# Wider first transfers, exponential sums in PSUM and a reordered front in an eight-core gated cross-attention and rank-16 expert kernel

## The chip, the cores and the metric

One Trainium2 chip, all 8 cores; every core runs the same program on its own four of the 32 batches. The metric is device time in microseconds of the slowest core. Engines: TensorE (PE; its weight loads are PEld), VectorE (DVE), ScalarE (ACT), GpSimd (POOL), and SyncE (SP), which here only issues transfers.

## What is computed

```python
x = x + tanh(g_xattn) * xattn(layernorm(x), ctx, Wq, Wk, Wv, Wskip)
x = x + tanh(g_ffn)   * ffn(layernorm(x), A, B, Wr)

# xattn, per batch: x is [64, 512], ctx is [64, 128]
q, k, v = Wq @ x, Wk @ ctx, Wv @ ctx
attention = softmax(q.T @ k / 8)              # [512, 128]
out = Wskip @ x + (attention @ v.T).T

# ffn, per row of 512 values: 64 experts of rank 16, the best 16 are used
scores = x @ Wr.T
G = softmax over the top 16 scores, zero elsewhere
h = einsum('nd,krd->nkr', x, A)
out = 2 * einsum('nkr,kdr->nd', h * G, B)
```

All data is fp32. x is (32, 64, 512), ctx (32, 64, 128), A (64, 16, 512), B (64, 512, 16), Wr (64, 512).

## The kernel before

A core's four batches of 64 channels are two tiles of 128 partitions x 512 columns. The weights of the attention are block-diagonal 128x128 matrices, so one matmul serves two batches. Every engine has its own list of instructions, written out by hand with semaphores; an engine does its list strictly in order, so the order of calls in the kernel is the order on the engine.

Transfers (lines 235 to 246 on SyncE's queue, 324 to 326 on ScalarE's): qk (query and key weights), ctx, the two x tiles as halves of 256 columns (rows of 1 KB), vs (value and skip weights and the two gates), A's group 0 in two halves, wr, A's groups 1 to 3, B's groups 0 to 3.

The front. TensorE runs 28 filler matmuls (`keep_busy`, line 800), multiplies the query and key weights (804), runs 8 fillers, and ScalarE copies the product to qk_bd (390). Two products with ctx (809) follow, 14 fillers, and ScalarE's four copies put them into g_bd (397). In the meantime VectorE takes the statistics of x tile 0 (447 to 454), GpSimd the power -1/2 (269), VectorE normalizes into xn (458).

The attention. For each tile t and each block q of 128 columns: the energies (670) go into a PSUM bank, VectorE takes the negated maximum (`largest`, 462), ScalarE the exponential with a running sum (`exps`, 348, two per block), VectorE the reciprocal of the sums (474), GpSimd the division (`divide`, 284; the last block's on VectorE, 469). TensorE turns the probabilities (`turn_prob`, 695), VectorE (480) or ScalarE (355) copies them to SBUF, and TensorE multiplies them by v (`attend`, 707) on top of the skip product (`skip`, 680). The banks of tile 1's energies are partly those of tile 0 (0 and 2), and those of tile 1's skip products are 3 and 1, so `skip(1, 0)` has to wait until tile 1's first energies (bank 3) are used up.

The second norm. VectorE adds x (486, 494, 498), ScalarE and VectorE centre the result (362, 505), TensorE turns it (721), ScalarE rounds it to xft_hi (367), VectorE takes the rest as xft_lo (511). ScalarE takes squares (375), GpSimd variance and power (278, 280).

The experts. fp32 products are made of high and low halves: high x high, high x low, low x high. ScalarE rounds A and B to high halves (`high_a0` 337, `split_a` 331, `split_b` 342, and wr at 411); GpSimd subtracts them to get the low halves (`low_a0` 299, `low_a` 290, `low_b` 294, wr at 312), VectorE makes those of B's last two blocks (576). `hidden` (769, 774, 779) makes h for four groups of A; the score products (739), the top 16 on VectorE and the gates' turn (752) are placed between. Then VectorE multiplies h by the gates (564), ScalarE and VectorE make its halves (387, 570), and the output products (`project`, 647 to 649) run over eight blocks of B. For tile 0 the two column halves are interleaved: one block index j is six matmuls, and the first of them waits for `b_lo_made` to be j + 1. VectorE adds (581) and SyncE stores.

GpSimd's list, in order: constants, `deviation_x(0)`, the divisions of tile 0 with `scale_skip` and `deviation_x(1)` between, `low_a0(0)`, three divisions of tile 1, wr's low half, `low_a0(1)`, `low_a(1)`, `deviation_x1(0)`, `deviation_x1(1)` (these wait for the squares), `low_a(2)`, `low_a(3)`, `low_b(0)` to `low_b(5)`.

Of the kernel before, what the change touches and what calls it, by code (L numbers as in the profile page):

```python
# [10 lines left out]
ACT = mybir.ActivationFunctionType  # L11
AX_X = mybir.AxisListType.X

P = 128
# [6 lines left out]
def build_program(batches, C, N, M, K, RANK):  # L21
# [16 lines left out]
    ctx_d = dram("ctx", [P, TILES, M])  # L38
    qk_d = dram("qk", [P, 2 * P])
    vs_d = dram("vs", [P, 2 * P + 2])  # L40
# [20 lines left out]
    qk = sb("qk_sb", [P, 2 * P])  # L61
    wq_bd, wk_bd = (qk[:, n * P:(n + 1) * P] for n in range(2))
    vs = sb("vs_sb", [P, 2 * P + 2])
    wv_bd, ws_bd = (vs[:, n * P:(n + 1) * P] for n in range(2))
    g_both = vs[:, 2 * P:2 * P + 2]
# [14 lines left out]
    ctx = sb("ctx_sb", [P, TILES, M])  # L80

# [12 lines left out]
    prob_sum = per_tile("prob_sum", [P, CHUNKS, 2])  # L94
# [67 lines left out]
    x0_in = sems("x0_in", 2)  # L162
    x1_in = sems("x1_in", 2)
    ctx_in = sem("ctx_in")
    qk_in = sem("qk_in")
    vs_in = sem("vs_in")
    wr_in = sem("wr_in")
# [63 lines left out]
    with stack, nc.Block() as block:  # L231

        @block.sync
        def _(sp):
            sp.dma_start(qk[:], qk_d).then_inc(qk_in, 16)
            sp.dma_start(x[0][:, N // 2:N], x_d[0, :, N // 2:N]).then_inc(x0_in[1], 16)
            sp.dma_start(x[1][:, N // 2:N], x_d[1, :, N // 2:N]).then_inc(x1_in[1], 16)
# [18 lines left out]
        def _(pool):  # L256
# [45 lines left out]
            divide(0, 0)  # L302
            scale_skip()
            divide(0, 1)
            deviation_x(1)
            divide(0, 2)
            divide(0, 3)
            low_a0(0)
            for q in range(CHUNKS - 1):
                divide(1, q)  # L310
# [12 lines left out]
        def _(act):  # L323
            act.dma_start(x[0][:, 0:N // 2], x_d[0, :, 0:N // 2]).then_inc(x0_in[0], 16)
            act.dma_start(ctx[:], ctx_d).then_inc(ctx_in, 16)
            act.dma_start(x[1][:, 0:N // 2], x_d[1, :, 0:N // 2]).then_inc(x1_in[0], 16)
# [17 lines left out]
            def exps(t, q):  # L344

                act.wait_ge(max_made[t], q + 1)
                for b in range(2):
                    w = nc.scalar.activation(prob[t][:, q, b, :], ps_e[t][q][:, b * M:(b + 1) * M], ACT.Exp,  # L348
                                             bias=minus_max[t][:, q, b:b + 1], accum_out=prob_sum[t][:, q, b:b + 1])
                w.then_inc(exp_made[t], 1)  # L350
# [40 lines left out]

            act.wait_ge(zeroed, 1)
# [6 lines left out]
            exps(0, 0)  # L399
            exps(0, 1)  # L400
            act.wait_ge(vs_in, 16)
            nc.scalar.activation(tanh_g[:], g_both, ACT.Tanh).then_inc(tanh_made, 1)
            exps(0, 2)
            exps(0, 3)
            high_a0(0)
            high_a0(1)
            split_a(1)
            for q in range(CHUNKS):
                exps(1, q)
            act.wait_ge(wr_in, 16)  # L410
            nc.scalar.activation(wr_hl[:, :, 0], wr_raw[:], ACT.Copy).then_inc(wr_hi_made, 1)
            copy_pt(1, 0)
            copy_pt(1, 1)
# [26 lines left out]
        def _(dve):  # L440
            nc.vector.memset(g_bd[:], 0.0).then_inc(zeroed, 1)

            def statistics(t):

                for s in range(2):
                    dve.wait_ge((x0_in if t == 0 else x1_in)[s], 16)
# [462 lines left out]
```

## Time and profile before

| | us |
|---|---|
| runs | 54.14, 54.56, 54.63 (median 54.56) |
| the profiled execution | 54.59 |
| its slowest core's span (core 2) | 52.7 |
| the eight cores' spans | 50.3 to 52.7 |
| PE busy on core 2 | 45.3 (86%) |
| DVE, ACT, POOL busy on core 2 | 26.8, 25.7, 27.4 |
| bytes moved by core 2 | 5.84 MB |

The spans of the cores are read first, as the metric is the slowest one's. A row of a timeline gives start, duration, engine, line, operation, out<-in, shapes, the count of merged instructions, and in brackets the idle time before with what ended it. A row of the chain of waits gives start, duration and what was then on the path.

### The profile page before, as it was taken

Reading aid. Unit: us, or ns where it says so; the run is one execution under the profiler, and the core shown is the slowest. Engines: PE = TensorE matmul, PEld = TensorE weight load, DVE = VectorE, ACT = ScalarE, POOL = GpSimd, SP = SyncE. Lnnn points to the kernel's source line nnn. Section 1 sums busy time; section 2 is a strip of 40 time slices with the busy share of each in tenths; the row PEclk is TensorE's granted clock in tenths of the full one; section 3 lists DMA queues with packets and bytes.
Section 4 is the critical chain, followed back from the end, with each engine's and each line's share of the span. In section 5 each row is a group of like instructions: output and inputs, shape, how many; then the busy total and the mean of one; then the engine's idle time right before and its main releaser. Section 6 shows DMA issues by size and latency. Waiting matters only on the chain.

```text
span 52.7 us, 1184 instructions; the slowest of 8 cores (50.3 to 52.7 us)
## 1 busy us (share of the span) xinstructions
PE 45.3 (86%) x341; PEld 40.5 (77%) x341; DVE 26.8 (51%) x85; ACT 25.7 (49%) x72; POOL 27.4 (52%) x35
## 2 busy tenths in 40 slices
PE   1999899708599999994999999999999999999900
PEld 1999698504477845663799999999999999999800
DVE  0303545992435793679803899918998105012030
ACT  0192081999619954784999299525954000000000
POOL 3400040099690489994078999999999600000000
PEclk9999999999755999999999999999999999999999
DMA  0399679999999995100000000000000000410202
GB/s 0 80 293 143 126 196 289 376 331 324 299 324 330 339 324 196 37 3 0 0 0 0 0 12 0 6 0 0 0 0 0 0 0 12 145 54 27 72 0 100
DMA packets 3030, 5.84 MB, mean 111 GB/s; under 512 B 336, under 2 KB 1872, under 8 KB 3024
## 3 DMA queue, kind: packets, MB, share of 16 engines
q1 hardware_dynamic: 2592, 5.38, 33.6%
q10 hardware_dynamic: 432, 0.39, 2.4%
q8 instruction: 3, 0.05, 0.4%
q14 instruction: 3, 0.02, 0.1%
HBM read 5.24 MB, written 0.52 MB: 110 GB/s over the span
## 4 chain that ended last, share of the span: by engine, by line
PE 70%; DVE 9%; DMA 8%; issue 4%; POOL 2%; ACTq 1%; DVEq 0%; POOLq 0%
DMA ctx_sb<-ctx 8%; PE bank L670 8%; PE bank L769 8%; PE bank L779 7%; PE bank L649 7%; PE bank L647 7%; PE bank L648 7%; PE bank L774 7%; PE bank L707 4%; PE bank L695 4%; DVE minus_max L462 2%; PE bank L809 2%; DVE xf L505 2%; PE bank L739 2%; PE bank L680 2%
## 5 line engine op out<-in xcount | busy, mean ns | idle before, releaser
L647 PE MATMUL bank<-b_hi,hgt_hi 128*128 128x256 f32 x32 | 9.0, 281 | 0.0
L648 PE MATMUL bank<-b_lo,hgt_hi 128*128 128x256 f32 x32 | 9.0, 281 | 0.0
L649 PE MATMUL bank<-b_hi,hgt_lo 128*128 128x256 f32 x32 | 9.0, 281 | 0.0
L294 POOL TENSOR_TENSOR b_lo<-b_raw,b_hi 128x512 fp32r<-128x512 f32 x6 | 8.6, 1460 | 0.0
L284 POOL TENSOR_TENSOR prob_n<-prob,prob_rec 128x256 f32<-128x256 f32 x7 | 4.3, 614 | 6.2 <-DVE prob_rec L474 6.2
L290 POOL TENSOR_TENSOR a_lo<-a_raw,a_hi 128x1024 fp32r<-128x1024 f32 x3 | 7.1, 2386 | 0.0
L348 ACT ACTIVATE prob<-bank,minus_max 128x128 f32<-128x128 f32 x16 | 5.7, 370 | 2.8 <-DVE minus_max L462 2.8
L800 PE MATMUL bank<-const-bfloat16-1.0 128*128 128x128 bf16 x57 | 5.8, 279 | 1.1 <-PEq L32 1.1
L670 PE MATMUL bank<-g_bd,xn 128*128 128x256 f32 x16 | 5.6, 511 | 0.9 <-DVE xn L458 0.9
L800 PEld LDWEIGHTS bank<-const-bfloat16-1.0 128*128 128x128 bf16 x57 | 5.3, 132 | 1.2 <-issue 1.1
L648 PEld LDWEIGHTS bank<-b_lo,hgt_hi 128*128 128x128 f32 x32 | 6.0, 189 | 0.0
L649 PEld LDWEIGHTS bank<-b_hi,hgt_lo 128*128 128x128 f32 x32 | 6.0, 189 | 0.0
L647 PEld LDWEIGHTS bank<-b_hi,hgt_hi 128*128 128x128 f32 x32 | 6.0, 189 | 0.0
L581 DVE TENSOR_TENSOR result<-bank,signed_x 128x256 f32<-128x256 f32 x4 | 1.6, 425 | 7.9 <-PE bank L649 7.9
L670 PEld LDWEIGHTS bank<-g_bd,xn 128*128 128x128 f32 x16 | 3.9, 260 | 2.0 <-issue 1.2
L462 DVE TENSOR_REDUCE minus_max<-bank 128x2 f32<-128x256 f32 x8 | 3.4, 425 | 3.0 <-PE bank L670 3.0
L769 PE MATMUL bank<-xft_hi,a_hi 128*128 128x256 f32 x32 | 4.6, 285 | 0.1
L779 PE MATMUL bank<-xft_hi,a_lo 128*128 128x256 f32 x32 | 4.6, 286 | 0.0
L774 PE MATMUL bank<-xft_lo,a_hi 128*128 128x256 f32 x32 | 4.4, 281 | 0.0
L769 PEld LDWEIGHTS bank<-xft_hi,a_hi 128*128 128x128 f32 x32 | 4.1, 188 | 0.3 <-issue 0.3
L774 PEld LDWEIGHTS bank<-xft_lo,a_hi 128*128 128x128 f32 x32 | 4.1, 188 | 0.0
L779 PEld LDWEIGHTS bank<-xft_hi,a_lo 128*128 128x128 f32 x32 | 4.1, 189 | 0.0
(89 smaller groups left out, 79.7 us busy)
## 6 DMA issues: line engine op xcount, KB each, us to landing
b_raw<-b SPq DMA_DIRECT2D x4, 512.0 KB, 12.4
a_raw<-a SPq DMA_DIRECT2D x3, 512.0 KB, 9.9
a_raw<-a SPq DMA_DIRECT2D x2, 256.0 KB, 7.4
out<-result SPq DMA_DIRECT2D x4, 128.0 KB, 1.7
x_sb<-x ACTq DMA_DIRECT2D x2, 128.0 KB, 4.4
x_sb<-x SPq DMA_DIRECT2D x2, 128.0 KB, 4.9
vs_sb<-vs SPq DMA_DIRECT2D x1, 129.0 KB, 6.4
qk_sb<-qk SPq DMA_DIRECT2D x1, 128.0 KB, 2.7
```

What stands on the lines that cost most here:

```text
L290: nc.gpsimd.tensor_tensor(a_lo[:, g], a_raw[:, g], a_hi[:, g].bitcast(F32), ALU.subtract).then_inc(a_lo_made, 1)
L294: nc.gpsimd.tensor_tensor(b_lo[:, j], b_raw[:, j], b_hi[:, j].bitcast(F32), ALU.subtract).then_inc(b_lo_made, 1)
L348: w = nc.scalar.activation(prob[t][:, q, b, :], ps_e[t][q][:, b * M:(b + 1) * M], ACT.Exp, bias=minus_max[t][:, q, b:b + 1], accum_out=pro ...
L462: nc.vector.tensor_reduce(minus_max[t][:, q, :], ps_e[t][q][:, 0:2 * M].rearrange("p (b m) -> p b m", m=M), axis=AX_X, op=ALU.max, negate= ...
L647: nc.tensor.matmul(dst, hi_l, hi_r, start=start, stop=False)
L648: nc.tensor.matmul(dst, hi_l, lo_r, start=False, stop=False)
L649: return nc.tensor.matmul(dst, lo_l, hi_r, start=False, stop=stop)
L670: nc.tensor.matmul(ps_e[t][q][:, 0:2 * M], xn[t][:, q * P:(q + 1) * P], g_bd[:, t].rearrange("p b m -> p (b m)"), start=True, stop=True).t ...
L769: nc.tensor.matmul(dst, a_hi[:, g, c, own], xft_hi[:, c], start=n == 0 and c == 0, stop=False)
L774: nc.tensor.matmul(dst, a_hi[:, g, c, own], xft_lo[:, c], start=False, stop=False)
L779: w = nc.tensor.matmul(dst, a_lo[:, g, c, own], xft_hi[:, c], start=False, stop=n == 1 and c == CHUNKS - 1)
L800: nc.tensor.matmul(unused[:, 0:P], ones, ones, start=True, stop=True)
```

## The change

It changes five things. x tiles come as whole transfers of 128 rows of 2 KB on ScalarE's queue; query, key and ctx of both tiles come as one transfer `qkc` of 2 KB per partition, first on SyncE's queue; the two gates leave vs and are a transfer `g` of 8 bytes per partition, third on ScalarE's queue. The sums of the exponentials are accumulated in two spare columns of the energies' PSUM bank instead of SBUF, so what reuses such a bank now waits for the reciprocals, not for the exponentials. The tanh is taken before the copies into g_bd. The statistics of tile 1 are taken before tile 0 is normalized, tile 1 is normalized between tile 0's maxima, and its first two energies are placed ahead of tile 0's skip products, with 8 fillers in front. On ScalarE and GpSimd the pieces that split A and wr are placed elsewhere in the lists.

```diff
-    ctx_d = dram("ctx", [P, TILES, M])
-    qk_d = dram("qk", [P, 2 * P])
-    vs_d = dram("vs", [P, 2 * P + 2])
+    qkc_d = dram("qkc", [P, 2 * P + TILES * M])
+    vs_d = dram("vs", [P, 2 * P])
+    g_d = dram("g", [P, 2])
...
         @block.sync
-            sp.dma_start(qk[:], qk_d).then_inc(qk_in, 16)
-            sp.dma_start(x[0][:, N // 2:N], x_d[0, :, N // 2:N]).then_inc(x0_in[1], 16)
-            sp.dma_start(x[1][:, N // 2:N], x_d[1, :, N // 2:N]).then_inc(x1_in[1], 16)
+            sp.dma_start(qkc[:], qkc_d).then_inc(qkc_in, 16)
             sp.dma_start(vs[:], vs_d).then_inc(vs_in, 16)
...
         @block.gpsimd
             deviation_x(0)
-            divide(0, 0)
+            deviation_x(1)
             scale_skip()
-            divide(0, 1)
-            deviation_x(1)
-            divide(0, 2)
-            divide(0, 3)
+            for t in range(TILES):
+                for q in range(CHUNKS if t < TILES - 1 else CHUNKS - 1):
+                    divide(t, q)
             low_a0(0)
-            for q in range(CHUNKS - 1):
-                divide(1, q)
             pool.wait_ge(wr_hi_made, 1)
...
         @block.scalar
-            act.dma_start(x[0][:, 0:N // 2], x_d[0, :, 0:N // 2]).then_inc(x0_in[0], 16)
-            act.dma_start(ctx[:], ctx_d).then_inc(ctx_in, 16)
-            act.dma_start(x[1][:, 0:N // 2], x_d[1, :, 0:N // 2]).then_inc(x1_in[0], 16)
+            act.dma_start(x[0][:, 0:N], x_d[0]).then_inc(x_in[0], 16)
+            act.dma_start(x[1][:, 0:N], x_d[1]).then_inc(x_in[1], 16)
+            act.dma_start(g_both[:], g_d).then_inc(g_in, 16)
...
-                                             bias=minus_max[t][:, q, b:b + 1], accum_out=prob_sum[t][:, q, b:b + 1])
+                                             bias=minus_max[t][:, q, b:b + 1], accum_out=ps_e[t][q][:, 2 * M + b:2 * M + b + 1])
...
+            act.wait_ge(g_in, 16)
+            nc.scalar.activation(tanh_g[:], g_both[:], ACT.Tanh).then_inc(tanh_made, 1)
             act.wait_ge(zeroed, 1)
...
-            exps(0, 0)
-            exps(0, 1)
-            act.wait_ge(vs_in, 16)
-            nc.scalar.activation(tanh_g[:], g_both, ACT.Tanh).then_inc(tanh_made, 1)
-            exps(0, 2)
-            exps(0, 3)
+            for q in range(CHUNKS):
+                exps(0, q)
             high_a0(0)
-            high_a0(1)
-            split_a(1)
             for q in range(CHUNKS):
                 exps(1, q)
-            act.wait_ge(wr_in, 16)
-            nc.scalar.activation(wr_hl[:, :, 0], wr_raw[:], ACT.Copy).then_inc(wr_hi_made, 1)
             copy_pt(1, 0)
+            high_a0(1)
             copy_pt(1, 1)
             copy_pt(1, 2)
             center(0, 0)
             center(0, 1)
             high_xft(0, 0)
+            high_xft(0, 1)
+            act.wait_ge(wr_in, 16)
+            nc.scalar.activation(wr_hl[:, :, 0], wr_raw[:], ACT.Copy).then_inc(wr_hi_made, 1)
             center(1, 2)
-            high_xft(0, 1)
             high_xft(1, 0)
             high_xft(1, 1)
             high_xft(1, 2)
+            split_a(1)
             square(0)
             square(1)
             split_a(2)
...
         @block.vector
             def reciprocals(t, q):
                 dve.wait_ge(exp_made[t], q + 1)
-                nc.vector.reciprocal(prob_rec[t][:, q, :], prob_sum[t][:, q, :]).then_inc(rec_made[t], 1)
+                nc.vector.reciprocal(prob_rec[t][:, q, :], ps_e[t][q][:, 2 * M:2 * M + 2]).then_inc(rec_made[t], 1)
...
             statistics(0)
             mean(0)
+            statistics(1)
             normalize(0, slice(0, P))
             normalize(0, slice(P, N))
+            mean(1)
             largest(0, 0)
             largest(0, 1)
+            normalize(1)
             largest(0, 2)
+            reciprocals(0, 0)
             largest(0, 3)
-            reciprocals(0, 0)
-            statistics(1)
-            reciprocals(0, 1)
-            mean(1)
             dve.wait_ge(v_made, 1)
             dve.wait_ge(tanh_made, 1)
...
+            reciprocals(0, 1)
+            largest(1, 0)
             reciprocals(0, 2)
-            normalize(1)
+            largest(1, 1)
             reciprocals(0, 3)
-            largest(1, 0)
-            largest(1, 1)
+            copy_pt(0, 0, 0)
+            copy_pt(0, 1, 1)
             largest(1, 2)
             reciprocals(1, 0)
             largest(1, 3)
-            copy_pt(0, 0, 0)
             reciprocals(1, 1)
-            copy_pt(0, 1, 1)
+            copy_pt(0, 2, 3)
             reciprocals(1, 2)
-            copy_pt(0, 2, 3)
             reciprocals(1, 3)
...
         @block.tensor
             def energies(t, q):
                 if (t, q) in ((1, 2), (1, 3)):
-                    pe.wait_ge(exp_made[0], 1 if q == 2 else 3)
+                    pe.wait_ge(rec_made[0], 1 if q == 2 else 3)
...
             def skip(t, s):
                 if (t, s) == (1, 0):
-                    pe.wait_ge(exp_made[1], 1)
+                    pe.wait_ge(rec_made[1], 1)
...
-            pe.wait_ge(qk_in, 16)
+            pe.wait_ge(qkc_in, 16)
             nc.tensor.matmul(ps_m[:, 0:P], wk_bd, wq_bd, start=True, stop=True).then_inc(m_made, 1)
             keep_busy(8, bank[7])
             pe.wait_ge(qk_made, 1)
-            pe.wait_ge(ctx_in, 16)
...
             value(0)
             value(1)
+            keep_busy(8, bank[7])
+            for q in range(2):
+                energies(1, q)
             skip(0, 0)
             skip(0, 1)
-            for q in range(CHUNKS):
+            for q in range(2, CHUNKS):
                 energies(1, q)
...
             attend(0, 0)
+            attend(0, 1)
             turn_prob(1, 0)
-            attend(0, 1)
             turn_prob(1, 1)
```

## Rows read from the trace of the kernel before

**Rows 1.** Spans and mean granted TensorE clock of two cores.

```profile
core 2: 52.7 us, clock 0.968
core 5: 52.6 us, clock 1.000
```

**Rows 2.** Chain of waits, core 2: start us, duration us, what.

```profile
1.50 4.26 DMA ctx_sb<-ctx
...
8.53 0.39 DVE minus_max L462
...
13.81 3.61 PE bank L670 x8
...
25.33 1.25 PE bank L769 x8
```

**Rows 3.** One stretch of core 2: busy time by engine, PEclk, DMA share, GB/s.

```profile
13.80:17.40 3.60, 3.59 (x10) 2.87 (x11) 1.35 (x4) 1.91 (x10) 1.84 (x2) 0.53 0.99 325
```

**Rows 4.** Timeline of core 3, 4.3 to 23.5 us.

```profile
4.34 0.77 PE L804 MATMUL bank<-qk_sb 128*128 128x128 f32 x2
...
6.74 0.74 DVE L458 TENSOR_SCALAR xn<-x_sb,mean_var,rstd 128x128 f32<-128x128 f32 x2 [0.80 <-POOL rstd L269]
...
8.01 1.72 DVE L462 TENSOR_REDUCE minus_max<-bank 128x2 f32<-128x256 f32 x4 [0.53 <-PE bank L670]
...
13.28 1.97 PE L670 MATMUL bank<-g_bd,xn 128*128 128x256 f32 x8 [0.87 <-DVE xn L458]
...
15.08 0.60 PE L695 MATMUL bank<-ident,prob_n 128*128 128x128 f32 x4
...
16.10 0.42 DVE L480 COPY prob_t<-bank 128x256 f32<-128x256 f32 x1
...
19.40 1.19 PE L707 MATMUL bank<-prob_t,v 128*64 128x256 f32 x12
...
21.31 1.38 DVE L505 TENSOR_SCALAR xf<-signed_x,minus_x_sum 128x128 f32<-128x128 f32 x2
...
23.46 1.25 PE L769 MATMUL bank<-xft_hi,a_hi 128*128 128x256 f32 x8
```

**Rows 5.** Timeline of core 3: GpSimd's list from 20 us, first output products.

```profile
20.06 2.35 POOL L290 TENSOR_TENSOR a_lo<-a_raw,a_hi 128x1024 fp32r<-128x1024 f32 x1
...
24.62 0.23 POOL L278 TENSOR_SCALAR variance<-square_sum 128x1 f32<-128x1 f32 x1 [2.21 <-ACT squares L375]
...
26.45 4.76 POOL L290 TENSOR_TENSOR a_lo<-a_raw,a_hi 128x1024 fp32r<-128x1024 f32 x2
...
31.18 8.53 POOL L294 TENSOR_TENSOR b_lo<-b_raw,b_hi 128x512 fp32r<-128x512 f32 x6
...
36.58 0.28 PE L647 MATMUL bank<-b_hi,hgt_hi 128*128 128x256 f32 x1
...
37.29 0.28 PE L647 MATMUL bank<-b_hi,hgt_hi 128*128 128x256 f32 x1
```

**Rows 6.** Chain of waits, core 5.

```profile
4.69 0.77 PE bank L804 x2
...
9.87 0.42 DVE minus_max L462
...
25.35 1.25 PE bank L769 x8
```

**Rows 7.** The page's DMA issues, core 2: KB, us from issue to landing.

```profile
qk_sb<-qk SPq DMA_DIRECT2D x1, 128.0 KB, 2.7
```

**Rows 8.** Three stretches of core 4, columns as in rows 3.

```profile
3.50:4.00 0.50, 0.50 (x7) 0.50 (x6) 0.00 (x0) 0.45 (x2) 0.00 (x0) 1.00 1.56 314
4.00:4.50 0.50, 0.50 (x5) 0.50 (x3) 0.43 (x2) 0.00 (x0) 0.00 (x0) 1.00 0.94 21
...
9.00:12.00 3.00, 1.78 (x8) 1.20 (x8) 1.91 (x10) 3.00 (x15) 2.50 (x5) 1.00 1.10 344
```

**Rows 9.** The tile x_sb on core 2: its four transfers, issue to landing.

```profile
DMA to landing us min/median/max: 2.9/4.9/6.0
```

More of the change, by code:

```diff
@@ L58, in sems @@
         return [sem(f"{name}{n}") for n in range(count)]
-    qk = sb("qk_sb", [P, 2 * P])
-    wq_bd, wk_bd = (qk[:, n * P:(n + 1) * P] for n in range(2))
-    vs = sb("vs_sb", [P, 2 * P + 2])
+    qkc = sb("qkc_sb", [P, 2 * P + TILES * M])
+    wq_bd, wk_bd = (qkc[:, n * P:(n + 1) * P] for n in range(2))
+    ctx = [qkc[:, 2 * P + t * M:2 * P + (t + 1) * M] for t in range(TILES)]
+    vs = sb("vs_sb", [P, 2 * P])
     wv_bd, ws_bd = (vs[:, n * P:(n + 1) * P] for n in range(2))
-    g_both = vs[:, 2 * P:2 * P + 2]
+    g_both = sb("g_sb", [P, 2])
     wr_raw = sb("wr_raw", [P, CHUNKS, K])
@@ L77, in build_program @@
     qk_bd = sb("qk_bd", [P, P])
-    ctx = sb("ctx_sb", [P, TILES, M])
     x = per_tile("x_sb", [P, N + 1])
@@ L93, in build_program @@
     prob = per_tile("prob", [P, CHUNKS, 2, M])
-    prob_sum = per_tile("prob_sum", [P, CHUNKS, 2])
     prob_rec = per_tile("prob_rec", [P, CHUNKS, 2])
@@ L159, in build_program @@
     gate = [bank[5][:, K:2 * K], bank[6][:, K:2 * K]]
[L162 to L165, printed above, removed]
+    x_in = sems("x_in")
+    qkc_in = sem("qkc_in")
     vs_in = sem("vs_in")
+    g_in = sem("g_in")
     wr_in = sem("wr_in")
@@ L445, in statistics @@
                 for s in range(2):
-                    dve.wait_ge((x0_in if t == 0 else x1_in)[s], 16)
+                    if s == 0:
+                        dve.wait_ge(x_in[t], 16)
                     nc.vector.bn_stats(stats[t][:, s, :], x[t][:, s * N // 2:(s + 1) * N // 2]).then_inc(ln1_step[t], 1)
@@ L653, in value @@
                     pe.wait_ge(vs_in, 16)
-                w = nc.tensor.matmul(ps_v[:, t * P:(t + 1) * P], ctx[:, t, :], wv_bd, start=True, stop=True)
+                w = nc.tensor.matmul(ps_v[:, t * P:(t + 1) * P], ctx[t], wv_bd, start=True, stop=True)
                 if t == TILES - 1:
@@ L806, in _ @@
             pe.wait_ge(qk_made, 1)
-            pe.wait_ge(ctx_in, 16)
             for t in range(TILES):
-                nc.tensor.matmul(ps_g[t][:, 0:M], qk_bd[:], ctx[:, t, :], start=True, stop=True).then_inc(g_made[t], 1)
+                nc.tensor.matmul(ps_g[t][:, 0:M], qk_bd[:], ctx[t], start=True, stop=True).then_inc(g_made[t], 1)
             keep_busy(14, bank[7])
@@ L887 @@
     tiles, chunks, groups = batches * C // P, D // P, K * RANK // (2 * P)
-    qk = np.ascontiguousarray(np.concatenate([block_diagonal(Wq), block_diagonal(Wk)], axis=1))
-    vs = np.ascontiguousarray(np.concatenate(
-        [block_diagonal(Wv.T), block_diagonal(Ws.T),
-         np.broadcast_to(g_xattn.reshape(1, 1), (P, 1)), np.broadcast_to(g_ffn.reshape(1, 1), (P, 1))], axis=1))
+    vs = np.ascontiguousarray(np.concatenate([block_diagonal(Wv.T), block_diagonal(Ws.T)], axis=1))
+    g = np.ascontiguousarray(np.concatenate(
+        [np.broadcast_to(g_xattn.reshape(1, 1), (P, 1)), np.broadcast_to(g_ffn.reshape(1, 1), (P, 1))], axis=1))
     wr = np.ascontiguousarray(Wr.reshape(K, chunks, P).transpose(2, 1, 0))
@@ L902 @@
             "x": np.ascontiguousarray(x[own].reshape(tiles, P, N)),
-            "ctx": np.ascontiguousarray(ctx[own].reshape(tiles, P, M).transpose(1, 0, 2)),
-            "qk": qk, "vs": vs, "wr": wr, "a": a, "b": b,
+            "qkc": np.ascontiguousarray(np.concatenate(
+                [block_diagonal(Wq), block_diagonal(Wk)] + list(ctx[own].reshape(tiles, P, M)), axis=1)),
+            "vs": vs, "g": g, "wr": wr, "a": a, "b": b,
         })
```

## The prediction

> **What bounds the kernel now.** I read the cores' spans first, then the chain of waits, then single stretches in order of time, and the transfers last. The profiled execution took 54.59 us: the slowest core's span of 52.7 us and 1.9 us around it. The median of the runs shown is 54.56 us, so sums made against this execution carry over. I cut each core at two marks: M, its first row-maximum of tile 0 (line 462), and L, the first matmul of the hidden stage (line 769). From L to the end core 2 takes 52.7 - 25.33 = 27.4 us and core 5 takes 52.6 - 25.35 = 27.25 [rows 1, 2, 6]. That stretch is dense TensorE work. From M to L core 3 takes 23.46 - 8.01 = 15.45 us, core 5 15.5, core 2 16.8 [rows 2, 4, 6]. Cores 2 and 5 are slowest for different reasons. Core 5 is late: M at 9.87 against 8.01 on core 3, its first product of weights at 4.69 against 4.34 and slower from there. Core 2 loses some 1.4 us between M and L: its eight matmuls of the second tile's energies take 3.61 us against 1.97 on core 3, and there its granted clock averages 0.53 of full, so most of it is at 1.2 of the 2.4 GHz [rows 2 to 4].
>
> **The output stage and its cover.** GpSimd makes the low halves of A and B. On core 3 it starts A's third and fourth group at 26.45 (4.76 us) and six blocks of B at 31.18 (8.53 us, 1.4 each), so B's are done at 39.71. TensorE's first output product starts at 36.58, and one block index, six matmuls, takes 37.29 - 36.58 = 0.71 us. The sixth block is therefore wanted at 36.58 + 5 x 0.71 = 40.15 [rows 5]. The slack is 0.44 us. It shows in no wait, and it is the number on which this change turns.
>
> **The front.** The change sends query, key and ctx as one 256 KB transfer where TensorE first needed only the 128 KB of qk. Before, qk landed 2.7 us after its issue at about 1.1, so at 3.8, and ctx on core 2 at 1.50 + 4.26 = 5.76 [rows 2, 7]. Now the first product waits until 512 KB have come (x tile 0 and qkc side by side), as ctx did. From that product to M core 3 took 8.01 - 4.34 = 3.7 us: product, its copy, the two ctx products, 22 fillers, one energy [rows 4]. So M is landing + 3.8. Bounds: landing as early as qk gives M = 7.6, 0.9 before core 2's 8.53; landing with ctx gives 9.6, 1.05 after it. Rows of 2 KB speak for a value between: on core 4, 314 GB/s flowed until 4.0, then 21 GB/s for half a microsecond, and 344 from 9.0 on, when rows of 2 and 4 KB came [rows 8]. The hole came once about four 128 KB transfers had moved, and the first four hold 900 KB now. I take the middle: M as before. Core 5 already holds a late landing and slow fillers, so it is the fitting base. The Trainium skill, page DMA: Bandwidth & Descriptors, section Why a DMA increments its semaphore by 16 and not by 1, gives 2 KiB per partition as the least that saturates the engines before the latest generation. By it the landing would be the early one; the 344 GB/s agree, but no row has a 2 KB transfer this early.
>
> Statistics of tile 1 now stand ahead of the normalization of tile 0 on VectorE, so x tile 1 is on this path too. From that normalization to M core 3 took 8.01 - 6.74 = 1.3 us [rows 4]; two statistics of 128x256 are an estimated 0.7 more (a maximum of that size takes 0.43). M is x1's landing + 2.0. Before, the last x half landed 6.0 us after issue at about 2.0, so at 8.0 [rows 9], which would give M = 10.0. It is now second on its queue, not third, and I expect it near 6.2: hidden behind the qkc path. The tanh also moved ahead of the copies into g_bd on ScalarE and waits for a new transfer, third on its queue, of 8 bytes per partition; if that comes between 6 and 7, it costs 0.2 us or nothing.
>
> **From M to L**, times after M. The normalization of tile 1 is ready at 1.6; before, the energies that wait for it began at 13.28 - 8.01 = 5.3. TensorE ends tile 0's energies, the values and eight fillers at 2.1, does two energies of tile 1 (0.49 each, from 1.97 for four), both skip products (1.0) and the last two energies, to 5.0. The first turn of probabilities follows at once, where it stood at 15.08 - 8.01 = 7.1 [rows 4]. So far 2.1 us are won. Then a new wait takes them back. With sums in PSUM, bank 3 is free only after the reciprocal of tile 1's first block, and skip(1, 0) waits for it; on VectorE that reciprocal stands behind two copies of turned probabilities, which wait for the turn. Turn done and seen 5.6, two copies (0.42 each) 6.4, a maximum 0.43, the reciprocal, skip(1, 0) at 7.2: TensorE idles from 5.4 to 7.2. The rest is the old order (turn, skip, attend, the copy of 512 columns between), with one piece more: high_a0(1), 0.54, now stands on ScalarE between the copies of tile 1's parts. Attend ends at 12.65, against 19.40 + 1.19 - 8.01 = 12.58. In the tail, VectorE's centring took 1.38 us while GpSimd ran a 2.35 us pass [rows 4, 5]; alone on SBUF it should take 0.7. But ScalarE's split of wr (an estimated 0.4) now stands ahead of its own centring, which closes at 14.85. L comes at 15.2, against 15.45: 0.25 us won at full clock, and on core 2 1.6 if its clock holds. Writing and reading the sums in PSUM appears in no row. The nearest, maxima read from PSUM, bound it at +-0.1 us per block; half a dozen stand in the path, so +-0.6, and I take 0.
>
> **From L to the end.** ScalarE's split of A's group 1 moved from before tile 1's maxima to after the last xft_hi, ahead of the squares, and GpSimd's in-order list waits there. Before, low_a(1) ran from 20.06 for 2.35 us, which is L - 3.4, and GpSimd then idled till 24.62. Now split_a(1) starts at L + 0.4 and takes about 1.1 (half GpSimd's pace); low_a(1) runs from L + 1.5 to L + 3.85; the two variances and powers, 26.45 - 24.62 = 1.83 us, end at L + 5.7. Behind them low_a(2) starts, where it started at 26.45 - 23.46 = L + 3.0 [rows 4, 5]. The whole list is 2.7 us late. B's sixth block is done at L + 16.25 + 2.7 = L + 18.95, and TensorE wants it at L + 16.7. It stalls 2.7 - 0.44 + 0.1 for the semaphore = 2.4 us, spread over block indices 1 to 5, at GpSimd's pace instead of 0.71. The gates and A's last low halves come late too, but both were made well ahead of their use, so they cost nothing. Bounds of the stall: 1.4 if GpSimd's 4.76 + 8.53 us of passes run 8% shorter, 2.8 if split_a(1) slips 0.4.
>
> **Sum**, on core 5: 52.6 + 0 - 0.25 + 2.4 = 54.75. Core 2 comes to 52.7 - 1.6 + 2.4 = 53.5, or 54.85 with its clock low again. So 54.75, plus 1.9 around: 56.6 us, 3.8% above 54.56.
>
> **Rivals.** *The front wins it back.* The first four transfers flow without the hole, qkc lands near 4.1 on the slowest core as well, its fillers run at full clock and M comes 1.6 us earlier: 56.6 - 1.6 = 55.0. For it: the 344 GB/s, and core 5's late front. Against: twice the bytes ahead of the first product. *The clock falls in the output stage.* In the stall TensorE is busy 0.71 of each 1.4 us for some 5 us. Energies cost 3.61 against 1.97 at the lower level; some 3 us of output matmuls at it cost 1.5 more, partly hidden by the stall: 58.0. *x tile 1 or g lands late*, at 8.0 or after, as the third transfers did: M 10.0 to 10.8 on the slowest core, 57.5. The Trainium skill, page DMA: Bandwidth & Descriptors, section Specifications, says that pieces under 512 bytes are moved by read-modify-write, which would make g slow; no row here prices it. *Faster: GpSimd catches up.* If its 13.3 us of passes run 15% shorter, as spans on that engine are rough, the stall falls to 0.4, and with 0.7 us from the front the time is 53.9. It decides where the two gains together pass 2.6 us. Against: the passes run at one pace throughout the trace, 2.35 to 2.38 us per group of A.
>
> **Chances.** Forecast 0.45, front 0.17, clock 0.15, late landing 0.13, faster 0.10. A measurement of this kernel tells about 1% from no change. Faster by over 1% (below 54.0): 0.10. Within 1% (to 55.1), most of the front rival: 0.15. Slower: 0.75. The range leaves out the faster case and the upper half of the clock case: 54.7 to 58.0.
>
> **What would show it.** GpSimd's first pass over B at L + 10.4 instead of L + 7.7, and output matmuls of line 648 spaced by it: the stall. TensorE idle 1.5 us or more before tile 1's first skip product, ended by a reciprocal: the new wait. M against 8.5 on core 2, and qkc's landing: the front. If GpSimd's passes over B end before TensorE reaches the sixth block index, the forecast is wrong at its centre.

## The result, and the profile after

The changed kernel takes 60.58 us (59.87 to 60.87) where the kernel before takes 54.56: a ratio of 1.105, 95% interval 1.091 to 1.119. The forecast was 56.6, its range ended at 58.0. The profiled execution took 60.61 us, with spans of 55.1 to 58.8 us against 50.3 to 52.7. Here and below a ratio compares undisturbed executions only, while a median takes all of them, so the two can differ by some tenths of a microsecond.

In the page of the slowest core, the largest share of the chain of waits by line is that of a transfer of 1 KB:

```profile
span 58.8 us, 1195 instructions; the slowest of 8 cores (55.1 to 58.8 us)
...
DMA g_sb<-g 15%; POOL b_lo L289 11%; PE bank L661 9%; ACT b_hi L334 5%; PE bank L638 5%; PE bank L640 4%; PE bank L639 4%; PE bank L671 3%; PE bank L686 3%; PE bank L698 3%; POOLq L228 3%; POOL rstd_f L275 2%; ACT a_hi L323 2%; PE bank L712 1%; PE bank L645 1%
```

The same two marks cut each core: M, the first row-maximum of tile 0 (line 453 now), and L, the first matmul of the hidden stage (760 now). M to L and L to the end of core 3, at full clock in both kernels, and of the other cores:

| | before | predicted | after |
|---|---|---|---|
| M, mean of eight cores | 8.39 | as before | 11.72 |
| M, latest core | 9.87 | as before | 12.86 |
| M to L, core 3 | 15.45 | 15.2 | 14.66 |
| M to L, other cores | 15.4 to 16.8 | 15.2 | 14.7 to 17.0 |
| L to end | 27.25 to 27.4 | 29.65 | 29.8 to 29.9 |
| slowest span | 52.7 | 54.75 | 58.8 |

Between the slowest cores, core 2 before and core 0 after, L went from 25.33 to 28.97 (3.6 us later), and L to the end grew by 2.5: together the 6.1 us between the spans.

**The front.** Core 0's timeline, VectorE's part and then ScalarE's, which answers to [rows 4] up to its first maximum:

```profile
6.28 0.75 DVE L438 BATCH_NORM_STATS2 stats<-x_sb 128x6 f32<-128x256 f32 x2 [4.55 <-DMA x_sb<-x]
...
8.77 0.75 DVE L438 BATCH_NORM_STATS2 stats<-x_sb 128x6 f32<-128x256 f32 x2 [1.37 <-DMA x_sb<-x]
9.44 0.72 DVE L449 TENSOR_SCALAR xn<-x_sb,mean_var,rstd 128x128 f32<-128x128 f32 x2
...
12.68 0.42 DVE L453 TENSOR_REDUCE minus_max<-bank 128x2 f32<-128x256 f32 x1 [2.15 <-PE bank L661]
```

```profile
7.01 0.28 ACT L382 ACTIVATE qk_bd<-bank 128x128 f32<-128x128 f32 x1 [3.05 <-PE bank L795]
10.43 0.20 ACT L385 ACTIVATE tanh_g<-g_sb 128x2 f32<-128x2 f32 x1 [3.14 <-DMA g_sb<-g]
10.57 1.13 ACT L391 ACTIVATE g_bd<-bank 64x128 f32<-64x128 f32 x4
```

Three late things follow one another on core 0, and the last one decides. The joined block lands late, so its product's copy runs at 7.01. Tile 1 lands at 8.7, and VectorE waits for it before it normalizes tile 0. ScalarE waits 3.14 us for g, and the four copies into g_bd, without which no energy can run, are queued behind. The DMA issues of core 0 (KB each, us from issue to landing) say how late:

```profile
x_sb<-x ACTq DMA_DIRECT2D x2, 256.0 KB, 6.2
...
qkc_sb<-qkc SPq DMA_DIRECT2D x1, 256.0 KB, 5.0
...
g_sb<-g ACTq DMA_DIRECT2D x1, 1.0 KB, 8.4
```

Then the energies of tile 0 run slower than before on six of the eight cores, at about half pace on five (3.56 to 3.75 us) and in part on core 6 (2.55): TensorE's timeline of core 5, and its busy time, granted clock, DMA share and GB/s in three stretches:

```profile
10.35 3.75 PE L661 MATMUL bank<-g_bd,xn 128*128 128x256 f32 x8 [2.90 <-ACT g_bd L391]
```

```profile
6.00:8.00 2.00, 1.44 (x20) 1.00 0.83 190
8.00:10.00 2.00, 0.00 (x0) 0.85 1.16 343
10.00:12.00 2.00, 1.65 (x4) 0.50 0.91 295
```

TensorE had stood idle for 2.9 us behind g_bd, and the clock was granted at 0.50, its 1.2 GHz level, when it started again; the same eight matmuls take 1.97 us at full clock. The idle time alone does not decide it: core 3 had stood idle for 2.52 us and took 1.97, core 7 for 0.80 us and took 3.75. Cores 0 and 7 show the same 3.75 us with a granted clock of 1.00 in their rows; why the row there doesn't show the lower level stays open.

**The hidden and output stages.** GpSimd's list on core 3 answers to [rows 5]:

```profile
24.50 0.73 POOL L304 TENSOR_TENSOR wr_hl<-wr_raw,wr_hl 128x256 fp32r<-128x256 f32 x1 [3.18 <-ACT wr_hl L407]
25.19 1.29 POOL L294 TENSOR_TENSOR a_lo<-a_raw,a_hi 128x512 fp32r<-128x512 f32 x1
26.89 2.40 POOL L285 TENSOR_TENSOR a_lo<-a_raw,a_hi 128x1024 fp32r<-128x1024 f32 x1 [0.40 <-ACT a_hi L323]
...
31.05 4.77 POOL L285 TENSOR_TENSOR a_lo<-a_raw,a_hi 128x1024 fp32r<-128x1024 f32 x2
35.76 8.53 POOL L289 TENSOR_TENSOR b_lo<-b_raw,b_hi 128x512 fp32r<-128x512 f32 x6
```

With L at 25.24 the third group of A starts at L + 5.8 (5.7 predicted, 3.0 before) and the first of B at L + 10.5 (10.4 predicted, 7.7 before). Two late pieces hold the list: GpSimd waits 3.18 us for wr's high half and then 0.40 us for group 1. The second wait is short only because the first stands ahead of it: in this trace group 1's high half was not there before 26.9, L + 1.6. TensorE's output products on core 3 meet the late list:

```profile
39.26 0.36 PE L638 MATMUL bank<-b_hi,hgt_hi 128*128 128x256 f32 x1 [0.59 <-DVE hgt_lo L561]
...
41.95 0.36 PE L638 MATMUL bank<-b_hi,hgt_hi 128*128 128x256 f32 x1 [0.31 <-POOL b_lo L289]
...
43.19 0.36 PE L638 MATMUL bank<-b_hi,hgt_hi 128*128 128x256 f32 x1 [0.30 <-POOL b_lo L289]
...
44.43 0.36 PE L638 MATMUL bank<-b_hi,hgt_hi 128*128 128x256 f32 x1 [0.29 <-POOL b_lo L289]
```

The last of them is the sixth block, which GpSimd ends at 35.76 + 8.53 = 44.29. Some 0.9 us of the 2.5 are lost ahead of the first product, at L + 14.0 instead of L + 13.1, which waits for VectorE, and the rest at three blocks that wait for GpSimd. VectorE's own low half of B, ahead in its list, took 2.84 us instead of 1.35 beside GpSimd's late pass; with the list early (experiment 6) it takes 1.30, and the first product stands at L + 13.1 again. The new wait of skip(1, 0) is there too, 1.42 us on core 3, ended by the reciprocal:

```profile
17.18 0.67 PE L671 MATMUL bank<-xn,skip_w 128*128 128x256 f32 x2 [1.42 <-DVE prob_rec L465]
```

### The profile page after: what moved, and what is told of

Its sections match the earlier page's. It is cut to its first block, busy times and chain, and to the rows that moved or that the text cites. A ratio compares the mean times of both kernels' runs of the same rounds, so it can differ in the third digit from the quotient of the medians.

```text
span 58.8 us, 1195 instructions; the slowest of 8 cores (55.1 to 58.8 us)
## 1 busy us (share of the span) xinstructions
PE 48.0 (82%) x349; PEld 42.4 (72%) x349; DVE 27.2 (46%) x85; ACT 25.5 (43%) x72; POOL 27.5 (47%) x35
## 4 chain that ended last, share of the span: by engine, by line
PE 36%; POOL 15%; DMA 15%; issue 11%; ACT 10%; POOLq 3%; DVE 2%; ACTq 2%; DVEq 0%
DMA g_sb<-g 15%; POOL b_lo L289 11%; PE bank L661 9%; ACT b_hi L334 5%; PE bank L638 5%; PE bank L640 4%; PE bank L639 4%; PE bank L671 3%; PE bank L686 3%; PE bank L698 3%; POOLq L228 3%; POOL rstd_f L275 2%; ACT a_hi L323 2%; PE bank L712 1%; PE bank L645 1%
## 5 line engine op out<-in xcount | busy, mean ns | idle before, releaser
L791 PE MATMUL bank<-const-bfloat16-1.0 128*128 128x128 bf16 x65 | 7.1, 292 | 1.1 <-PEq L32 1.1
L791 PEld LDWEIGHTS bank<-const-bfloat16-1.0 128*128 128x128 bf16 x65 | 6.5, 138 | 1.2 <-issue 1.1
L264 POOL TENSOR_TENSOR rstd<-mean_var,minus_half 128x1 f32<-128x1 f32 x2 | 1.1, 550 | 7.5 <-DVE mean_var L445 7.5
L438 DVE BATCH_NORM_STATS2 stats<-x_sb 128x6 f32<-128x256 f32 x4 | 1.5, 418 | 5.5 <-DMA x_sb<-x 5.5
```

Source lines behind the costliest of these rows:

```text
L791: nc.tensor.matmul(unused[:, 0:P], ones, ones, start=True, stop=True)
```

## The experiments

Times are medians. The kernel before, run beside each group of experiments, took 54.52 us (1 to 4), 54.32 (5 to 8) and 54.63 (9 to 12). A ratio to it is given where its interval could be had.

**1. The tanh late again** (changed kernel).

```diff
-            act.wait_ge(g_in, 16)
-            nc.scalar.activation(tanh_g[:], g_both[:], ACT.Tanh).then_inc(tanh_made, 1)
             act.wait_ge(zeroed, 1)
...
             exps(0, 1)
+            act.wait_ge(g_in, 16)
+            nc.scalar.activation(tanh_g[:], g_both[:], ACT.Tanh).then_inc(tanh_made, 1)
             exps(0, 2)
```

> The changed kernel, with one edit: the tanh of the gates and its wait for g go back between the exponentials of chunks 1 and 2 of tile 0. Theory (the tanh on ScalarE holds up g_bd, and with it the energies, because the 8-byte rows of g land last, at 8.6 to 10.5 us): the first row-maximum, now at 10.6 to 12.9 us, falls back to 1.27 us behind the normalization of the first 128 columns, which itself starts at 7.1 to 9.5: 2.1 us less on the slowest cores (0, 4, 7), 1.85 on the mean. Time near 58.4, ratio to before 1.07. If the stretch up to the hidden stage also gets its clock back, 57.6. Rival (the late x tile 1 alone sets the front, g only lands beside it): the first maximum moves by under 0.7 us, time 60 to 60.6. Prediction's theory of the tanh (0.2 us or nothing): the same as this rival.

58.71 us (57.56 to 59.48). The mean of M fell from 11.72 to 9.93, the latest from 12.86 to 11.03: 1.8 us each, near the theory's 1.85 on the mean and 2.1 on the latest. M to L is 14.8 to 15.0 on all eight cores, so most of the half pace went with the idle time. The wait for g cost 1.8 us of M; the medians differ by 1.9, with no ratio to confirm it.

**2. Tile 1's statistics behind tile 0's normalization as well.**

```diff
-            statistics(1)
             normalize(0, slice(0, P))
             normalize(0, slice(P, N))
+            statistics(1)
             mean(1)
```

> As the kernel with the tanh late, and the statistics of x tile 1 stand on VectorE behind the two normalizations of tile 0 instead of ahead of them. Theory (what is left of the late front is VectorE waiting for x tile 1 at 7 to 8.8 us ahead of work that needs tile 0 alone): the first normalization starts 1.6 us behind the statistics of tile 0, which start at 4.7 to 6.9 us, so at 6.3 to 8.5, and the first maximum stands at 7.6 to 9.8 us, about 1 to 2.3 us earlier than with the tanh late alone; time 56.8 to 57.4. Rival (g_bd is the later one anyway, since q, k and ctx land late too): the maximum moves by under 0.4 us against the tanh late alone.

57.97 us, ratio 1.063 (1.055 to 1.070). My 56.8 to 57.4 was too low. On three of the four cores where tile 0 lands early M is 8.4 to 8.7 (9.75 on the fourth). On the others it is 10.2 to 11.6, and there the rival holds: g_bd, made of the late joined block, comes as late as the normalization or later. The mean of M is 9.91, against 9.93 in experiment 1: by it this edit alone won nothing. Core 1, ScalarE and VectorE:

```profile
9.25 1.13 ACT L389 ACTIVATE g_bd<-bank 64x128 f32<-64x128 f32 x4 [1.10 <-PE bank L801]
```

```profile
7.42 0.75 DVE L440 BATCH_NORM_STATS2 stats<-x_sb 128x6 f32<-128x256 f32 x2 [5.69 <-DMA x_sb<-x]
...
11.61 0.86 DVE L455 TENSOR_REDUCE minus_max<-bank 128x2 f32<-128x256 f32 x2 [0.52 <-PE bank L663]
```

**3. The tanh late, and all transfers as before** (the changed order of the engines kept; diff: the transfer lines of the change undone).

> The changed kernel with the tanh late, and with all transfers as before the change: q and k weights alone, ctx of its own, each x tile in two halves on two queues, g inside the block of value and skip weights. The order of the engines is otherwise the changed one. Theory (the transfers of 2 KB per partition land later than the small ones on the loaded cores: tile 0 starts its statistics at 6.9 instead of 5.9 us there, tile 1 at 8.8): the halves of tile 0 land by 5.9 us and those of tile 1 within 1 us of that, so the first normalization starts by 8.2 and the first maximum is 0.8 us or more earlier than with the tanh late alone; time near 57. Rival (the sizes of the transfers don't matter, bytes in front do): the same time as with the tanh late alone, within 0.4 us.

58.85 us, ratio 1.078 (1.069 to 1.087): no gain over experiment 1, and the mean of M is 9.99 against 9.93. The theory fell. The pieces of tile 0 land early, but VectorE now waits until 8.17 for tile 1, as [rows 9] would have it (landing at 8.0). The changed order is late with either kind of transfer, core 0:

```profile
6.29 0.21 DVE L450 BATCH_NORM_AGGREGATE mean_var<-stats 128x2 f32<-128x12 f32 x1
8.17 0.75 DVE L443 BATCH_NORM_STATS2 stats<-x_sb 128x6 f32<-128x256 f32 x2 [1.67 <-DMA x_sb<-x]
8.84 0.72 DVE L454 TENSOR_SCALAR xn<-x_sb,mean_var,rstd 128x128 f32<-128x128 f32 x2
```

**4. The kernel before with the new transfers alone** (diff: the transfer lines of the change; the tanh waits for g where it waited for vs).

> The kernel before, with only the transfers of the change: query, key and ctx in one block, each x tile whole on ScalarE's queue, g of its own behind them. Its engines keep their order, so tile 1 and the tanh are wanted late. Theory (late landings only cost where the changed order waits for them): tile 0 whole starts its statistics at 4.7 to 6.9 us and ends them 0.33 us later than its second half did alone; the slow cores give 1.1 us, the quick ones gain 0.3; time 54.6 to 55.7, ratio 1.00 to 1.02. Rival (the transfers are bad by themselves): ratio 1.04 or more.

56.75 us, ratio 1.034 (1.014 to 1.053). Over my 55.7 and nearer the rival: the transfers cost some 1.8 us by themselves by the ratio, 2.2 by the medians. M is 7.87 to 9.38 on four cores and 10.35 to 11.74 on the other four, one of each pair 0/1, 2/3, 4/5, 6/7. All eight qkc landings show it: 3.2 to 3.6 us after issue on cores 0, 3, 4, 7, and 4.9 to 5.4 on their partners. Two rows from 2 to 4 us, core 0 and core 1 (busy times by engine, clock, DMA share, GB/s):

```profile
2.00:4.00 2.00, 2.00 (x22) 1.98 (x19) 0.00 (x0) 1.49 (x2) 0.29 (x1) 1.00 0.83 234
...
2.00:4.00 2.00, 2.00 (x22) 1.98 (x19) 0.00 (x0) 1.49 (x2) 0.28 (x1) 1.00 0.79 179
```

**5. Only the split of A's group 1 early again** (changed kernel).

```diff
             high_a0(0)
+            split_a(1)
             for q in range(CHUNKS):
                 exps(1, q)
...
             high_xft(1, 2)
-            split_a(1)
```

> The changed kernel; only the split of weight block 1 (split_a(1)) goes back ahead of the exponentials of tile 1. Prediction's theory (that split is what makes the second GpSimd product list late by 2.4 us): from the first hidden matmul to the end 27.3 us again instead of 29.86, and the time falls by 2.4 to near 58.2. Rival, from the trace after (GpSimd stands 3.2 us waiting for the high half of wr, not for block 1; block 1 then costs it only 0.4 more): GpSimd still reaches the low half of block 1 no earlier than 0.4 us before its time now, so hidden-to-end is 29.4 and the time 60.1.

60.24 us. L to the end is 29.4 on seven cores and 29.6 on one: the rival to the tenth. GpSimd still waits 3.17 us for wr. Taking back the split that the prediction blamed gives 0.45 us as long as wr's stays late; the other way round, only wr's early, was not run.

**6. That split and wr's high half early** (changed kernel; beside the edit of 5, wr's wait and copy stand ahead of copy_pt(1, 0)).

> The changed kernel; both the split of block 1 and the high half of wr (its wait and its copy) go back ahead, to where they stood before the change. Both theories of the late list: GpSimd's waits of 3.2 and 0.4 us are gone, the low half of block 1 starts 3.2 us or more before the first hidden matmul ends its first block, hidden-to-end 27.3 us, 2.5 less; time near 58.0. ScalarE has 1.2 us more ahead of the exponentials of tile 1, where it idles 1.6 us anyway, so the stretch from the first maximum to the first hidden matmul keeps its 14.7 to 14.8 at full clock. Rival (the stall comes from contention in the output stage, VectorE's last low half taking 2.84 us instead of 1.37, not from the list): hidden-to-end stays above 29.

60.74 us, ratio 1.119 (1.106 to 1.132). L to the end did fall, to 27.2 to 27.4 on four cores (28.3 to 28.5 on the others), but M to L grew from 14.7 at best to 16.0 at best and 18.2 at worst. So the list was the stall: the rival's contention came with it, as VectorE's low half of B takes 1.30 us again. But something that the late splits had spared came back. Core 7, VectorE, GpSimd and TensorE:

```profile
23.61 2.30 DVE L496 TENSOR_SCALAR xf<-signed_x,minus_x_sum 128x128 f32<-128x128 f32 x2
```

```profile
23.29 2.33 POOL L285 TENSOR_TENSOR a_lo<-a_raw,a_hi 128x1024 fp32r<-128x1024 f32 x1
```

```profile
25.86 0.73 PE L712 MATMUL bank<-ident,xf 128*128 128x128 f32 x4 [1.79 <-DVE xf L496]
```

VectorE's two centrings, 0.48 us in the changed kernel, take 2.30 us here, until GpSimd's low half of group 1, begun 0.32 us before them, has ended at 25.62. TensorE waits 1.79 us for them.

**7. What I took for the best of both** (transfers as before, tanh as in 1, tile 1's statistics behind two maxima, splits early in ScalarE's idle time, which the diff shows with the loop over q written out; run together with 6).

```diff
             exps(1, 1)
+            split_a(1)
             exps(1, 2)
             exps(1, 3)
+            act.wait_ge(wr_in, 16)
+            nc.scalar.activation(wr_hl[:, :, 0], wr_raw[:], ACT.Copy).then_inc(wr_hi_made, 1)
```

> What I take to be the best of both: all transfers as before the change, tanh between the exponentials of tile 0, statistics of x tile 1 behind the first two maxima of tile 0, the split of block 1 between exponentials 1 and 2 of tile 1, the high half of wr behind exponential 3 of tile 1; the rest (sums in the score bank, early normalization and scores of tile 1, skip weights early) stays as changed. Theory: the first maximum stands where it stood before (8.4 us on the mean), from there to the first hidden matmul 14.8 to 15.2 us against 15.45, hidden-to-end 27.3: 0.3 to 0.6 us faster than before, 54.0 to 54.3, ratio 0.990 to 0.995. Rival (the old transfers bring tile 1 at 8 us and the statistics behind the second maximum still hold up the third): first maximum to hidden 15.5 or more, ratio 1.00 to 1.01.

57.39 us, ratio 1.045 (1.031 to 1.059). A miss by 3 us. M is back (8.09 on the mean), M to L is 17.5 on every core: again the centrings, 2.30 us, beside a low half begun 0.32 us earlier. TensorE stands idle 1.8 us for them, and L to the end, expected at 27.3, is that on two cores only; on the other six it is 28.4 to 28.75. There the clock drops behind the idle time, core 0:

```profile
25.00:27.00 2.00, 1.91 (x11) 1.70 (x11) 1.36 (x5) 1.78 (x6) 0.22 (x1) 0.69 0.00 0
27.00:29.00 2.00, 2.00 (x11) 2.00 (x11) 0.00 (x0) 2.00 (x4) 1.77 (x4) 0.50 0.00 0
```

**8. The kernel before with both splits late**, where the change has them.

```diff
-            split_a(1)
             for q in range(CHUNKS):
                 exps(1, q)
-            act.wait_ge(wr_in, 16)
-            nc.scalar.activation(wr_hl[:, :, 0], wr_raw[:], ACT.Copy).then_inc(wr_hi_made, 1)
...
             high_xft(0, 0)
+            act.wait_ge(wr_in, 16)
+            nc.scalar.activation(wr_hl[:, :, 0], wr_raw[:], ACT.Copy).then_inc(wr_hi_made, 1)
...
             high_xft(1, 2)
+            split_a(1)
```

> The kernel before, with only these two moved: the high half of wr behind the two high halves of tile 0's transposed block, the split of block 1 behind the last high half of tile 1, as in the change. Theory (the late list alone costs the stall): hidden-to-end 29.6 to 29.9 instead of 27.3 at the same clock, the front untouched (first maximum 8.4 on the mean), ScalarE 1.6 us less ahead of the exponentials of tile 1, worth at most 0.3 in front of the hidden stage: time 56.6 to 57.1, ratio 1.04 to 1.046. Rival (the stall needs the changed order as well): under 1 us, ratio under 1.02.

56.22 us, ratio 1.036 (1.018 to 1.053). L to the end 29.7 to 29.9, as expected: the stall needs nothing else of the change. But M to L is 14.73 at full clock, 0.7 less than before, where I allowed 0.3, because the centrings take 0.48 instead of 1.38 us. At the same place the whole changed kernel has 14.66, so its sums in PSUM and early energies won nothing measurable there at full clock.

**9. Kernel 7 with one wait.**

```diff
             low_a0(1)
+            pool.wait_ge(xf_made[1], 2)
             low_a(1)
```

> The kernel of the run before called best of both, with one wait more: GpSimd's low half of block 1 starts only when VectorE has done its two centrings of tile 1. Theory (VectorE's centring took 2.30 us for two instead of 0.48 because the 2.34 us low half of block 1 had just started on GpSimd, and VectorE got on only when that ended): the centrings take 0.48 us, first maximum to first hidden matmul 14.7 to 14.9 us instead of 17.5; GpSimd starts the low half of block 1 0.8 us later but stood idle 2.2 us behind it for the squares anyway, so hidden-to-end stays at 27.3 to 27.6. Time 57.4 less 2.4: 54.5 to 55.0 with the clock as it was, 53.7 if the slow cores get full clock back. Rival (the centring is slow for another reason, such as its own operands or the transfers at that time): it still takes 2 us or more, and the time stays within 0.5 of 57.4.

53.81 us, ratio 0.988 (0.981 to 0.995): 1.2% faster than the kernel before, and 3.6 us faster than 7 by the medians (some 3.1 by the two ratios). Core 3, VectorE and GpSimd:

```profile
22.12 0.48 DVE L504 TENSOR_SCALAR xf<-signed_x,minus_x_sum 128x128 f32<-128x128 f32 x2
```

```profile
22.81 2.39 POOL L289 TENSOR_TENSOR a_lo<-a_raw,a_hi 128x1024 fp32r<-128x1024 f32 x1 [0.97 <-DVE xf L504]
```

M to L is 15.8 on all eight cores, 1.7 less than in 7 but not the 14.8 expected: tile 1 is normalized later than in the changed kernel (M + 2.7 against M + 0.8 on core 3). L to the end is 27.5 on all eight, so the clock's drop behind L is gone too. Neither stretch is shorter than the 15.45 and 27.25 before, so the gain lies elsewhere: in the six executions one core of 48 has a mean clock below 0.98, in those of the kernel before 46 of 136. Its slowest core loses no 1.4 us as core 2 did in [rows 2, 3]. There TensorE had stood idle for 1.67 and 0.88 us just ahead of tile 1's energies; in this kernel, with the changed order of the energies, the idle times there are 0.77 and 0.28 us. So the changed order seems to pay through the clock; the rows fit, but no run changes that order alone.

**10. The kernel before with the same wait** (same diff).

> The kernel before, with the same one wait: the low half of block 1 on GpSimd starts behind VectorE's two centrings of tile 1. Theory: the centrings take 0.48 us instead of 1.38, first maximum to first hidden matmul 14.7 instead of 15.45 on cores at full clock, hidden-to-end 27.3 to 27.5: 0.5 to 0.7 us faster than before, 53.8 to 54.0, ratio 0.987 to 0.990. Rival (the list, with 0.44 us of slack, gets late by the later start): hidden-to-end 27.9 or more and no gain.

54.26 us, ratio 0.994 (0.985 to 1.003): no difference that this can tell. M to L is 14.55 at full clock, 0.9 won, and L to the end 27.7, 0.4 lost, as GpSimd's third group starts at L + 3.6 instead of L + 3.0, which is more than the slack of 0.44 in [rows 5]. But in its executions 42 of 96 cores are below 0.98 in clock, and in the profiled one these have 15.8 to 17.7 from M to L.

**11. The kernel before with only the x tiles whole.**

```diff
-            sp.dma_start(x[0][:, N // 2:N], x_d[0, :, N // 2:N]).then_inc(x0_in[1], 16)
-            sp.dma_start(x[1][:, N // 2:N], x_d[1, :, N // 2:N]).then_inc(x1_in[1], 16)
...
-            act.dma_start(x[0][:, 0:N // 2], x_d[0, :, 0:N // 2]).then_inc(x0_in[0], 16)
+            act.dma_start(x[0][:, 0:N], x_d[0]).then_inc(x_in[0], 16)
             act.dma_start(ctx[:], ctx_d).then_inc(ctx_in, 16)
-            act.dma_start(x[1][:, 0:N // 2], x_d[1, :, 0:N // 2]).then_inc(x1_in[0], 16)
+            act.dma_start(x[1][:, 0:N], x_d[1]).then_inc(x_in[1], 16)
```

> The kernel before; only the x tiles go whole (2 KB per partition) on ScalarE's queue, with ctx between them; query and key weights, ctx and the value block stay. Theory (one core of each pair 0/1, 2/3, 4/5, 6/7 gets 150 to 195 GB/s between 2 and 4 us and the other 235 to 270, once transfers are of 2 KB per partition): the pairs part in x tile 0 only, its statistics start at 4.8 on one core of a pair and 6 to 7 on the other; the weights' product still starts early; slowest first maximum 10.0 to 10.5, time 55.2 to 55.8, ratio 1.01 to 1.023. Rival (the joined query, key and ctx block is what costs, by its 256 KB ahead of the first product): time within 0.4 of before.

55.97 us, ratio 1.019 (1.002 to 1.037). The time is nearly that of the theory and its reason is wrong. No pair parts (200 to 247 GB/s on all cores from 2 to 4 us), and tile 0 is early everywhere, its statistics start at 4.4 to 5.1 us. What is late is ctx, now behind 256 KB on its queue: on core 2 it lands 6.0 us after issue, 4.3 before, and M there is 11.17.

**12. The kernel before with only query, key and ctx joined, and g apart.**

```diff
-            sp.dma_start(qk[:], qk_d).then_inc(qk_in, 16)
+            sp.dma_start(qkc[:], qkc_d).then_inc(qkc_in, 16)
...
-            act.dma_start(ctx[:], ctx_d).then_inc(ctx_in, 16)
             act.dma_start(x[1][:, 0:N // 2], x_d[1, :, 0:N // 2]).then_inc(x1_in[0], 16)
+            act.dma_start(g_both[:], g_d).then_inc(g_in, 16)
```

> The kernel before; only query and key weights and ctx are joined into one block of 2 KB per partition, and g has its own transfer, last on ScalarE's queue; the x tiles stay in halves on two queues. Theory (256 KB must land before the first product instead of 128 KB, and the copy of the score weights is late on half of the cores): the copies of g_bd start at 7.5 to 8.5 us on the slow cores instead of 6 to 7, first maximum there 9.7 to 10.5, time 55.4 to 56.0, ratio 1.015 to 1.027; with the whole x tiles both together gave 56.75. Rival (only the x tiles matter): within 0.4 of before.

55.20 us (54.80 to 57.50), too wide to call. The profiled execution shows the parting here: of each of the pairs 2/3, 4/5 and 6/7 one core has M at 7.8 to 8.0 (229 to 243 GB/s) and the other at 9.9 to 10.1 (188 to 202); pair 0/1 has 8.2 and 8.9. So the partners part with the joined block, and furthest when the x tiles go whole too. They can part without either: in the profile of the kernel before, cores 4 and 5 have M at 7.56 and 9.87 (261 and 209 GB/s).

## Why the prediction was wrong

The direction was right, the sum was 4 us short, and the step that failed is the front, "M as before". The slowest core is core 0, the sum was made on core 5: M came at 12.68 instead of 9.87 (2.8 us), M to L took 16.29 instead of 15.2 (1.1 us, the half pace behind the late front), L to the end 29.83 instead of 29.65 (0.2 us).

- **The front.** Forecast no change, measured 3.3 us on the mean. What decided is the rival "x tile 1 or g lands late", at which I put 0.13, with M 10.0 to 10.8 on the slowest core; it was 12.86 at the latest, past the rival's own bound. Two terms of the step are wrong. g "between 6 and 7, costs 0.2 us or nothing": it lands 6.6 to 8.5 us after its issue at 2.0, and experiment 1 prices it at 1.8 us. x tile 1 "near 6.2, hidden": its statistics start at 6.4 to 8.8. And a third was mis-sized: I took the middle of two bounds for qkc's landing, 3.8 and 5.76. It landed at about 4.5 on four cores and at 5.8 to 6.6 on the other four, at the late bound or past it, and the rows of 2 KB did not bring the early landing that I let them speak for. The metric is the slowest core, so the late bound, M 9.6 and more, was the one to take. On these four late cores TensorE also ran slowly behind its 1.6 to 2.4 us of waiting for qkc: the 14 fillers took 1.70 us instead of 0.98.
- **Two causes that hide each other.** Without the wait for g, M is still 1.5 us late on the mean (9.93 against 8.39), by the new transfers and by VectorE's wait for tile 1. The new transfers in the order of before give 9.62 (experiment 4), the old transfers in the changed order 9.99 (experiment 3), and moving tile 1's statistics back with the new transfers left in 9.91 (experiment 2). Either cause is enough, so taking away one wins nothing; with both gone M is 8.09 (experiment 7).
- **The small transfer.** g, 128 pieces of 8 bytes, landed 1 to 2 us behind tile 1. In experiment 12, with less in front of it on its queue, it landed 3.9 to 5.8 us after issue. The Trainium skill, page DMA: Bandwidth & Descriptors, section Specifications, has pieces under 512 bytes moved by read-modify-write. No run here tells a slow piece from a full queue.
- **M to L.** 15.2 against 14.66 at full clock. The new wait behind the reciprocal came at its place, M + 5.2 to 6.6 instead of 5.4 to 7.2. The centrings took 0.48 and not 0.7 us. I had put them 0.7 us slow before for being beside GpSimd's pass (it was 0.9), and did not ask what would happen if that pass began just ahead of them; here it could not, since the late splits had moved it away.
- **The clock.** I had the clock drop as a rival in the output stage. It dropped in front, where TensorE stood idle for g_bd: up to 1.8 us on six cores.
- **L to the end.** 2.4 us forecast, 2.5 to 2.6 measured. The size and the path are right: GpSimd's sixth block of B ended at L + 19.05, forecast L + 18.95. The culprit is only half named: wr's late high half would hold the list back 2.1 us by itself (experiment 5), and the late split_a(1) on its own, by its row in the result, nearly the whole way; no run has it late alone. I had priced wr's split only on ScalarE and not followed its reader in GpSimd's list. That the late gates "cost nothing" holds only behind the stall: the first output product came 0.9 us later after L than before.

As to the change itself: the late splits have one good effect, which the trace of before shows only in part. They keep GpSimd's long pass away from VectorE's centrings (0.7 us won, experiment 8) and pay 2.5 us of stall for it. One wait gets most of both: centrings of 0.48 us with L to the end at 27.5 (experiment 9) or 27.7 (experiment 10).

## What to carry to other kernels

Where the metric is the slowest core, take the late bound of each transfer in the front, and put no wait for a late, small transfer ahead of work on the same engine that needs another. When a producer moves, walk through every consumer's in-order list: the first wait in it may be for the piece that looked cheap. Before moving a GpSimd pass, look which VectorE instruction will meet it and which of the two begins first.

## What the runs showed of the hardware

- **VectorE waits out a GpSimd instruction that began first.** Two centrings (fp32, SBUF to SBUF): 0.48 us alone, 1.38 when they began 1.25 us into a 2.35 us pass [rows 4, 5], 2.30 when 0.32 us into one (experiments 6, 7), always ending some 0.3 us after the pass; one wait takes it away (9). That is the lock that the Trainium skill, page SBUF — State Buffer, section Who interferes with whom, describes for VectorE's two-port modes: whoever issues first has the shared ports for the whole instruction. The trace agrees in the waiting; no row shows the mode of an instruction.
- **Two neighbouring cores part.** With the joined block and whole tiles, one core of each pair moved 151 to 194 GB/s between 2 and 4 us and the other 214 to 271 (the changed kernel, experiments 2 and 4), and which one it is differs from pair to pair and run to run. The pairs' sums are 367 to 463. In the kernel before each core has 209 to 261 and the pairs 445 to 470. By the Trainium skill, page HBM Reference, section Specifications (TRN2), the two cores of a pair share their memory's bandwidth, and with both streaming each gets about its share. In these first microseconds the measurement is otherwise: within a pair the rates differ by a factor of up to 1.7, and both are below what core 5 moves from 8 to 10 us (343 GB/s). Why they are stays open.
- **A gap in TensorE's work can be paid twice.** After 2.9 us without work the next eight matmuls took 3.75 us instead of 1.97, at a granted clock of 0.50 (core 5 of the changed kernel). After 1.8 us without work, L to the end took 1.1 to 1.5 us more on six cores of experiment 7 and no more on two. Whether it happens is not told by the length of the gap: 2.52 us cost nothing on core 3 of the changed kernel.
